# Sums of squares by a plain f32 product with the folded squares stationary

**Profiler page.** One profiled execution on the slowest core, in us unless ns is written; L12 is line 12 of the kernel. 1 busy time (PEld: TensorE's weight loads), 2 busy tenths in 40 slices (PEclk: granted clock), 3 DMA queues, 4 the chain that ended last, 5 costly groups with the idle time before them and its releaser, 6 DMA issues. The chain is left out here.

```text
span 322.7 us, 7973 instructions
## 1 busy us (share of the span) xinstructions
PE 306.8 (95%) x2516; PEld 302.3 (94%) x2516; DVE 259.8 (81%) x813; ACT 198.4 (61%) x425; POOL 204.4 (63%) x226
## 2 busy tenths in 40 slices
PE   2899999999999999999999999999999999999990
PEld 2799999999999999999999999999999999999980
DVE  1575878888997787799778779987877998788794
ACT  3465655766666666666666666766667666665641
POOL 3716646667756766775676677667666766665542
PEclk9999999999999999999999999999999999999996
DMA  7510102120122211011111101211110112100002
GB/s 182 168 42 0 36 1 67 67 64 17 53 67 66 68 65 40 31 59 65 65 65 65 53 29 48 65 65 65 65 56 37 37 65 65 65 33 35 33 27 106
DMA packets 10432, 18.56 MB, mean 58 GB/s; under 512 B 1136, under 2 KB 1904, under 8 KB 10416
## 3 DMA queue, kind: packets, MB, share of 16 engines
q1 hardware_dynamic: 10048, 17.70, 16.7%
q0 software_dynamic: 80, 0.26, 0.7%
q10 hardware_dynamic: 288, 0.39, 0.4%
HBM read 9.96 MB, written 8.39 MB: 57 GB/s over the span
## 5 line engine op out<-in xcount | busy, mean ns | idle before, releaser
L804 POOL TENSOR_TENSOR x_l<-x_in,x_h 128x512 fp32r<-128x512 f32 x32 | 42.0, 1314 | 75.2 <-ACT x_h L408 75.0
L632 DVE CUSTOM_DVE_ANT_0 ssq_diag<-ps_ssq,ident 128x128 f32<-128x128 f32 x64 | 16.0, 288 | 39.5 <-PE ps_ssq L307 39.5
L428 ACT ACTIVATE x<-r,shift,rstd 128x256 f32<-128x256 f32 x64 | 35.0, 595 | 18.7 <-DVE shift L599 17.9
L810 POOL TENSOR_TENSOR xb<-x_in,bias_in 128x512 f32<-128x512 f32 x32 | 41.8, 1305 | 7.4 <-DVE shift L669 3.4
L827 POOL TENSOR_TENSOR s_l<-s,s_h 128x512 fp32r<-128x512 f32 x31 | 40.3, 1300 | 9.1 <-ACT s_h L455 6.9
L820 POOL TENSOR_SCALAR x<-r,rstd,shift 128x256 f32<-128x256 f32 x62 | 34.8, 571 | 6.2 <-DVE shift L669 6.1
L443 ACT CAST gT_h<-ps_g 128x512 fp32r<-128x512 f32 x32 | 18.8, 586 | 30.2 <-PE ps_g L228 30.2
L455 ACT CAST s_h<-s 128x512 fp32r<-128x512 f32 x32 | 19.9, 622 | 25.9 <-DVE s L626 25.9
L841 POOL TENSOR_TENSOR fold_l<-fold,fold_h 128x256 fp32r<-128x256 f32 x31 | 22.9, 739 | 16.0 <-ACT fold_h L468 16.0
L414 ACT CAST yT_h<-ps_y 128x512 fp32r<-128x512 f32 x32 | 18.7, 586 | 20.2 <-PE ps_y L228 20.1
L220 PE MATMUL ps_rel<-gT_h,x1T_h 128*128 128x256 f32 x128 | 28.1, 301 | 0.0
(11 more groups left out here) (102 smaller groups left out, 1011.7 us busy)
## 6 DMA issues: line engine op xcount, KB each, us to landing
x_in<-in_x_dram SPq DMA_DIRECT2D x31, 256.0 KB, 2.6
out_dram<-x SPq DMA_DIRECT2D x31, 256.0 KB, 2.0
x_in<-in_x_dram ACTq DMA_DIRECT2D x1, 256.0 KB, 4.3
adj_in<-in_adj_dram SPq DMA_DIRECT2D x1, 256.0 KB, 4.1
w_in<-in_L_gnn_weight_dram SPq DMA_DIRECT2D x1, 256.0 KB, 4.5
bias_in<-in_L_gnn_bias_dram POOLq DMA_DIRECT2D x1, 256.0 KB, 8.0
wv_in<-in_L_gnn_Wv_dram SPq DMA_DIRECT2D x1, 256.0 KB, 8.2
wq_in<-in_L_gnn_Wq_dram SPq DMA_DIRECT2D x1, 256.0 KB, 7.7
```

Of the source, the lines that this page charges most:

```text
L428: last = nc.scalar.activation(x1[b.slot][:, t], r[b.slot][:, t], ACT.Identity, bias=shift1[b.slot][:, t:t + 1], scale=rstd1[b.slot][:, t:t ...
L804: nc.gpsimd.tensor_tensor(x_l[b.slot][:], x_in[b.slot][:], x_h[b.slot][:].bitcast(F32), ALU.subtract).then_inc(x_l_ready, 1)
L810: nc.gpsimd.tensor_tensor(xb[b.slot][:], x_in[b.slot][:], bias_in[:], ALU.add).then_inc(xb_ready, 1)
```

**Old kernel.**

| | us |
|---|---|
| median of 3 runs | 327.55 (327.49 to 327.66) |
| profiled execution, its span | 322.7 |
| TensorE matmul busy | 306.8 (95%) |
| TensorE weight load busy | 302.3 (94%) |
| VectorE busy | 259.8 (81%) |
| ScalarE busy | 198.4 (61%) |
| GpSimd busy | 204.4 (63%) |

**Reference program.**

```python
y = jnp.einsum('nm,bmd->bnd', adj, x)
out = jnp.einsum('bnd,do->bno', y, weight) + bias          # layer 0
x = _layernorm(x + out)
q = jnp.einsum('bnd,ed->bne', x, Wq)                        # layer 1
k = jnp.einsum('bnd,ed->bne', x, Wk)
v = jnp.einsum('bnd,ed->bne', x, Wv)
rel = adjacency.T[None, :, :] * jnp.einsum('bnd,bmd->bnm', q, k)
rel = rel / jnp.linalg.norm(rel, axis=2, keepdims=True)
x = _layernorm(x + jnp.einsum('bnm,bmd->bnd', rel, v))
```

**Modification.** The matrix of ones becomes one column in plain f32. The folded squares, unsplit and in f32, become the stationary operand, one matmul for each 128 of the 256 rows, and the column of ones is streamed. The sum of a row then lands in that row's partition. The splitting of the fold and the picking of the diagonal are removed, and ScalarE takes the root from PSUM. GpSimd's fold now waits on the sum instead of on the low part.

```diff
-        ones = sb("ones", [P, P], F32R)
+        ones = sb("ones", [P, 1])
...
             def sum_squares(b):
                 if b.bank_reused:
-                    pe.wait_ge(ssq_halves, 2 * b.b)
+                    pe.wait_ge(norm_ready, b.b)
...
-                nc.tensor.matmul(ps_ssq[:, 0], ones[:], fold_h[b.slot][:], start=True, stop=False)
-                nc.tensor.matmul(ps_ssq[:, 0], ones[:], fold_l[b.slot][:], start=False, stop=True).then_inc(sum_done, 1)
+                for t in range(T):
+                    last = nc.tensor.matmul(ps_ssq[:, 0, t:t + 1], fold[b.slot][:, t * P:(t + 1) * P], ones[:],
+                                            start=True, stop=True)
+                last.then_inc(sum_done, 1)
...
-                nc.scalar.copy(fold_h[b.slot][:], fold[b.slot][:]).then_inc(fold_h_ready, 1)
...
             def row_norm(b):
-                act.wait_ge(ssq_halves, 2 * b.b + 2)
-                nc.scalar.activation(norm[b.slot][:], ssq[b.slot][:], ACT.Sqrt).then_inc(norm_ready, 1)
+                act.wait_ge(sum_done, b.b + 1)
+                nc.scalar.activation(norm[b.slot][:], ps_ssq[:, 0, 0:T], ACT.Sqrt).then_inc(norm_ready, 1)
...
-            def pick_sums(b):
-                dve.wait_ge(sum_done, b.b + 1)
-                for t in range(T):
-                    nc.vector.tensor_tensor_reduce(out=ssq_diag[b.slot][:, t], in0=ps_ssq[:, 0, t * P:(t + 1) * P],
-                                                   in1=ident[:], scale=1.0, scalar=0.0, op0=ALU.mult, op1=ALU.add,
-                                                   accum_out=ssq[b.slot][:, t:t + 1]).then_inc(ssq_halves, 1)
...
-                pick_sums(b3)
+                y_lo(b0)
                 if b4:
                     variance_2(b4)
-                y_lo(b0)
                 x1T_lo(b1)
...
                 if b.slot_reused:
-                    pool.wait_ge(fold_l_ready, b.b - RING + 1)
+                    pool.wait_ge(sum_done, b.b - RING + 1)
                 nc.gpsimd.tensor_tensor(fold[b.slot][:], s_sq[b.slot][:, 0], s_sq[b.slot][:, 1],
                                         ALU.add).then_inc(fold_ready, 1)
...
-                nc.gpsimd.tensor_tensor(fold_l[b.slot][:], fold[b.slot][:], fold_h[b.slot][:].bitcast(F32),
-                                        ALU.subtract).then_inc(fold_l_ready, 1)
```

More of the change, by code:

```diff
@@ L108, in gnn_two_layers @@
         fold = ring("fold", [P, N])
-        fold_h, fold_l = ring("fold_h", [P, N], F32R), ring("fold_l", [P, N], F32R)
-        ssq_diag = ring("ssq_diag", [P, T, P])
         r2 = ring("r2", [P, T, D])
@@ L118, in gnn_two_layers @@
         shift1, shift2 = ring("shift1", [P, T]), ring("shift2", [P, T])
-        ssq, norm, inv_norm = ring("ssq", [P, T]), ring("norm", [P, T]), ring("inv_norm", [P, T])
+        norm, inv_norm = ring("norm", [P, T]), ring("inv_norm", [P, T])
         ps_y, ps_h, ps_x1T, ps_g = bank("ps_y"), bank("ps_h"), bank("ps_x1T"), bank("ps_g")
@@ L152, in gnn_two_layers @@
         s_h_ready, s_l_ready = sem("s_h_ready"), sem("s_l_ready")
-        fold_h_ready, fold_l_ready = sem("fold_h_ready"), sem("fold_l_ready")
-        last_s_l_ready, last_fold_ready, last_fold_l_ready = sem("last_s_l_ready"), sem("last_fold_ready"), sem("last_fold_l_ready")
+        last_s_l_ready, last_fold_ready = sem("last_s_l_ready"), sem("last_fold_ready")
         xb_ready, r_ready, s_ready = sem("xb_ready"), sem("r_ready"), sem("s_ready")
-        sq_ready, fold_ready, ssq_halves = sem("sq_ready"), sem("fold_ready"), sem("ssq_halves")
+        sq_ready, fold_ready = sem("sq_ready"), sem("fold_ready")
         norm_ready, inv_norm_ready = sem("norm_ready"), sem("inv_norm_ready")
@@ L299, in sum_squares @@
                 if b.bank_reused:
-                    pe.wait_ge(ssq_halves, 2 * b.b)
+                    pe.wait_ge(norm_ready, b.b)
                 if b.last:
-                    pe.wait_ge(last_fold_l_ready, 1)
+                    pe.wait_ge(last_fold_ready, 1)
                 else:
-                    pe.wait_ge(fold_l_ready, b.b + 1)
-                nc.tensor.matmul(ps_ssq[:, 0], ones[:], fold_h[b.slot][:], start=True, stop=False)
-                nc.tensor.matmul(ps_ssq[:, 0], ones[:], fold_l[b.slot][:], start=False, stop=True).then_inc(sum_done, 1)
+                    pe.wait_ge(fold_ready, b.b + 1)
+                for t in range(T):
+                    last = nc.tensor.matmul(ps_ssq[:, 0, t:t + 1], fold[b.slot][:, t * P:(t + 1) * P], ones[:],
+                                            start=True, stop=True)
+                last.then_inc(sum_done, 1)
             def await_s_lo(b):
@@ L490, in step @@
                 g_hi(b1)
-                fold_hi(b2)
                 std_1(b0)
@@ L528, in _ @@
             g_hi(batch(1))
-            fold_hi(batch(0))
             std_1(batch(2))
@@ L544, in _ @@
             g_hi(batch(B - 1))
-            fold_hi(batch(B - 2))
             v_hi(batch(B - 1))
@@ L549, in _ @@
             square(batch(B - 1))
-            fold_hi(batch(B - 1))
             std_2(batch(B - 3))
@@ L696, in _ @@
             nc.vector.memset(eps[:], EPS).then_inc(eps_ready, 1)
-            nc.vector.memset(ones[:].bitcast(F32), 1.0).then_inc(ones_ready, 1)
+            nc.vector.memset(ones[:], 1.0).then_inc(ones_ready, 1)
             dve.wait_ge(adjT_h_ready, 1)
@@ L744, in _ @@
             weigh(batch(B - 2))
-            pick_sums(batch(B - 3))
             x1T_lo(batch(B - 1))
@@ L766, in _ @@
             dve.wait_ge(sq_ready, B)
-            dve.wait_ge(fold_l_ready, B - RING)
+            dve.wait_ge(sum_done, B - RING)
             nc.vector.tensor_tensor(fold[last.slot][:], s_sq[last.slot][:, 0], s_sq[last.slot][:, 1],
                                     ALU.add).then_inc(last_fold_ready, 1)
[L770 to L773, removed]
             invert_norm(batch(B - 2))
@@ L776, in _ @@
             residual_2(batch(B - 2))
-            pick_sums(batch(B - 1))
             shift_2(batch(B - 3))
@@ L848, in step @@
                 fold_squares(b2)
-                fold_lo(b2)
                 if b4:
@@ L878, in _ @@
             fold_squares(batch(B - 2))
-            fold_lo(batch(B - 2))
             await_layernorm_2(batch(B - 4))
```

**Estimate beforehand.** The prediction took TensorE to bound the kernel where the change acts, with VectorE in the path at the end. It summed 327.55 + 3.8 (sums) - 1.2 (end) = 330.2 us, range 324.3 to 339.

**Outcome.** About level: a run takes 0.36% more time than it did.

The kernel took 329.02 us after the change (median of 5 runs, 327.21 to 329.34) against 327.62 us before (5 runs, 327.49 to 328.06): the medians differ by 1.40 us, and the ratio over all the runs is 1.0036, 95% interval 1.0021 to 1.0051. The forecast was 2.65 us slower.

A forecast was written before the change was run, and what follows sets the result against it.

The forecast's parts named there:

- the work taken from VectorE, ScalarE and GpSimd: Steady part: two pickings, a 128x256 copy and a subtraction fewer per batch buy nothing, since TensorE is busy 49.99 of fifty us.
- an f32 product would be two loads: Sums on TensorE, taken as likeliest: two loads per product, 0.36 us for both, 0.12 more per batch.
- one load each: Sums on TensorE, strongest opposite case: 0.18 us for both products, 2 us less over 32 batches; with the end, 324.4 us.
- the case of four loads per product: Sums on TensorE: four loads and passes per product, 0.72 us, 0.48 more per batch, 341 us; about half of that held possible.
- the end would gain 1.2 us: After TensorE runs out, the subtraction and last pickings leave VectorE's path before the last residual: 1.2 us less.
- the net cost of the sums: Sums on TensorE over 32 batches: 0.12 us more per batch, 3.8 us more in all.
- the reading of one step of before: TensorE before: products start at 154.45 and 154.57, transposes at 154.69, so the sums were put at 0.24 us per batch.

**Why the prediction was right in direction and too high.**

**Main cause.** The kernel became slower because TensorE, which is busy without a gap in every full step, spends more on the sums: each plain f32 product is two weight loads and two passes, and the two products of a batch take 0.37 us with one streamed column against 0.24 us for the two float32r products with 256 columns; the transposes behind them take 0.39 against 0.35 us. Between the y product (adjacency times x, the first of a batch's products) of the fourth batch and that of the last lie 28 full steps. With the folded squares and two columns of ones in float32r (which leaves out the low part of the squares) and nothing else changed from the kernel after, these steps shrank by 5.57 us, and the kernel took 320.2 us on a chip where the kernel before takes 325.4. With the f32 products put into the kernel before and all other engines working as before, the same 28 steps took 265.25 us, exactly as with the whole change, against 262.71 before; on that chip the kernel was slower by 1.1%.

**What was right.** That the work taken from VectorE, ScalarE and GpSimd buys nothing in the steps: shown by that same equality of 265.25 us. That an f32 product would be two loads at the transposes' 0.09 us: the trace has 128 records for 64 products, and 0.36 us were forecast for the pair and 0.37 measured. (The 0.09 is a mean over four records in a row; it doesn't hold for two, which took 0.14 us as float32r and not the 0.18 that the forecast had for one load each.) The Trainium skill says otherwise in "FP8 and Floating Point Precision", section TensorE Precision Notes: true FP32 is 4 passes through the array. Here two matmul records per instruction are seen, and the measurement decides; the case of four loads per product, put at 341 us (341.7 by its own terms), did not come. That the end would gain 1.2 us: from the y of the last batch on, 29.11 us became 28.00, a gain of 1.11, and with the f32 products alone that stage stayed at 29.20.

**The step that failed.** The forecast put the net cost of the sums at 0.12 us per batch times 32, 3.8 us, on the reading of one step of before. It was 2.54 us over the 28 full steps; the last four batches' sums lie in the last stage, where they cost 0.09 us together (29.20 against 29.11). Two errors lie in the step, of opposite sign:

- The 0.12 was too small. Against an undisturbed step of before, 9.31 us, a step grew by 0.17: 0.13 in the sums and 0.04 in the transposes, which had been taken as unchanged. Over 28 steps that is 265.25 - 260.59 = 4.66 us. Both numbers are of kernels with GpSimd's bias addition narrowed to 16 columns, one with the change and one without.
- The base was too low. The rows of one short step were taken for all of them. Twelve of the 28 were 0.14 to 0.20 us longer, since the transposes waited for a layer norm that GpSimd's bias addition had held up: beside it VectorE's small operation for that norm took 1.27 us and not 0.16; with that addition narrowed in the kernel before, its 28 steps went from 262.71 to 260.59 us. After the change nothing waits there any more, and the same narrowing wins nothing (265.25 us either way). So 2.12 us of the sums' cost were already paid as a wait.

4.66 - 2.12 = 2.54 us, and with 1.11 less at the end 1.43, where the medians differ by 1.40. That the forecast's 3.8 us lies between 2.54 and 4.66 is luck: the transposes left out hid part of the wait left out, and with the right cost per step but the same base the forecast would have been further off.

**What stays open.** Why the transposes are slower behind the sums. They take 0.35 us behind 256 streamed columns and 0.39 to 0.41 behind one or two, and also 0.38 where they had waited. The whole difference lies between the starts of the first and the second of the four: 0.11 us in a short step of before, 0.14 after the change and where they had waited (0.143 and 0.135), 0.165 behind the float32r sums; the others are 0.11 us apart in all of them. That the load of the second transpose then has no long matmul to run under is a guess; no run tests it.

**The spans.** The profiled spans differ by 4.2 us, of which 2.77 lie ahead of the fourth batch. In six profiles of kernels with nearly the same beginning this stage lasted 30.85, 30.88, 30.92, 32.36, 33.22 and 33.65 us, in no order that follows the change.

**What to carry to other kernels.**

Where TensorE bounds the steps, a matmul is not cheap because it streams one column: behind another short one it took 0.11 us here, against 0.12 us for one with 256 columns, and in f32 that price is paid twice. A one-pass format made the same rearrangement a gain of about 5 us, at the price of the low part of the squares. Before a cost is added per step, look at several steps and not at one: some may hold a wait on the same engine that swallows part of it, and a wait that the profile calls "issue" can be traced by looking for what ended 0.15 us before. And where the start of a kernel is unsteady by 2 us, compare the same stage in two traces rather than the spans.

**What the hardware showed beyond that.**

- An f32 matmul of 128x128 weights and one column is two weight loads and two matmul records; a float32r one with two columns is one of each. The price of a record is the same in both: the first of a batch's sums starts 0.03 us ahead of the next, and every further start is 0.11 us on (four f32 records 0.37 us, two float32r ones 0.14). The f32 transposes of 128 columns are 0.11 us apart too. The Trainium skill, "TensorE: Matmul & The Clock Gate", section Weight-path perf modes, says that fast weight load is off for FP32 inputs; no run here shows what that costs, since the loads of the f32 and of the float32r sums both last 0.19 us.
- A VectorE operation on 128x2 elements took 1.27 us when a GpSimd addition of 128x512 had begun 0.04 us before it, and 0.16 us when it began first, 0.11 us ahead; its mean fell from 624 to 204 ns when the addition was narrowed. The Trainium skill's "SBUF — State Buffer", section Terms, calls it a port pair shared by the two, held for a whole instruction; this trace agrees for this pair of operations.
- The transposes started 0.14 us after the end of the ScalarE operation they waited for, in all 13 late steps of before.
